# Local attention: a rolled two-tile loop replaced by an unrolled four-tile pipeline

## The edit

The loop is gone: all engines run written-out periods i = -2 to 17. In a period, tile i is scored and exponentiated, tile i-1's probabilities are turned and weighed, tile i+2's k and q are made and rotated, and tile i-2 is projected. Turns of keys, queries and probabilities go to two banks of their own (`ps_t`), so the two `ps_s` banks hold scores only. The 16 source tiles are turned at the start, four to a bank, and `hT` keeps all of them. `kT` keeps all keys (in the memory of `heads_out`). The masks are written by four 64-row by 64-column matmuls instead of two of 128 by 128, and the scores alternate over the same four quadrants. The raising of the norms to a minimum moves from VectorE to GpSimd. Squares now wait for the rotation of the same tile. There are two buffers of probabilities and three of q's inverse norms. Cut to its core:

```diff
-    i = np.arange(P)[:, None]
+    i = np.arange(P)[:, None] % WIN
     slot = np.arange(2 * WIN)[None, :]
-    hidden = (i % WIN < slot - WIN) | (i % WIN > slot)
-    both = np.stack([np.where(hidden | ((i < WIN) & (slot < WIN)), HIDE, 0.0), np.where(hidden, HIDE, 0.0)])
+    hidden = (i < slot - WIN) | (i > slot)
+    both = np.stack([np.where(hidden | (slot < WIN), HIDE, 0.0), np.where(hidden, HIDE, 0.0)])
...
-        hT = sb("hT", [P, 1 + P])
+        hT = sb("hT", [P, 1 + T])
...
+        inv_norm_q = sb("inv_norm_q", [P, 3, FH])
...
-        kT = sb("kT", [P, FH // 2, WIN + P])
+        kT = mem.heads_out[:, :].rearrange("p (j t) -> p j t", t=T)
...
-        probs = sb("probs", [P, FH, SLOTS])
+        probs = sb("probs", [P, 2, FH, SLOTS])
...
-        ps_kT = psum("ps_kT", [P, FH // 2, P])
-        ps_qT = psum("ps_qT", [P, FH // 2, P])
+        ps_t = [psum(f"ps_t{n}", [P, 4, P]) for n in range(2)]
...
-
...
+            def add(x, n):
+                pool.wait_ge(rotated[x], 3 * n + 3)
+                nc.gpsimd.tensor_tensor(straight[x][:, :, :], straight[x][:, :, :], turned[x][:, :, :],
+                                        ALU.add).then_inc(added[x], 1)
...
+            def invert(x, n):
+                pool.wait_ge(norms_ready[x], n + 1)
+                if x == "k":
...
+                nc.gpsimd.tensor_scalar(norms[x][:, :], norms[x][:, :], TINY, None, ALU.max).then_inc(raised[x], 1)
+                pool.wait_ge(raised[x], n + 1)
+                nc.gpsimd.tensor_tensor(out, norms[x][:, :], minus_half[:, :], ALU.pow).then_inc(inverted[x], 1)

...
+            for i in periods:
+                if here(i + 2):
+                    add("k", i + 2)
+                    add("q", i + 2)
+                    invert("k", i + 2)
+                    invert("q", i + 2)
...
+            def turn_src(g):
+                for n in range(TPC):
+                    mm = nc.tensor.transpose(src_banks[g][:, n * P:(n + 1) * P], src[:, g * TPC + n, :], mem.ident[:, :])
+                mm.then_inc(src_turned, 1)
...
+            def make_kq(n):
+                pe.wait_ge(hT_ready, 2 * (n // TPC + 1))
+                for x, out in (("k", ps_k), ("q", ps_q)):
+                    if n:
+                        pe.wait_ge(squared[x], n)
+                    make(x, out[:, :, :].rearrange("p h d -> p (h d)"), n)
...
             def score(i):
                 pe.wait_ge(T_ready["k"], i + 1)
                 pe.wait_ge(T_ready["q"], i + 1)
...
+                if i:
+                    pe.wait_ge(exped, FH * i)
+                else:
+                    pe.wait_ge(hT_ready, 4)
+                rows = [slice(half * FD, (half + 1) * FD) for half in range(2)]
+                for w in range(2):
+                    for half, r in enumerate(rows):
+                        mask = mem.window_masks[r, 1 if i or w else 0, :].unsqueeze(1).broadcast_to([WIN, 4, SLOTS])
+                        nc.tensor.matmul(ps_s[w * WIN:(w + 1) * WIN, half, :, :], mem.ident_bf[r, r], mask,
+                                         start=True, stop=False, skip_group_check=True)
+                for j in range(4):
+                    for w in range(2):
+                        q = slice(w * WIN, (w + 1) * WIN)
+                        skip = WIN if i == 0 and w == 0 else 0
+                        key0 = i * P + (w - 1) * WIN + skip
+                        for half, r in enumerate(rows):
+                            mm = nc.tensor.matmul(ps_s[q, half, j, skip:SLOTS], qT[r, j, q],
+                                                  kT[r, j, key0:key0 + SLOTS - skip], start=False, stop=(j == 3),
                                                   skip_group_check=True)
-                    mm.then_inc(scored, 1)
...
             def turn_probs(i, half):
                 pe.wait_ge(exped, i * FH + 4 * half + 4)
+                if here(i + 1):
+                    pe.wait_ge(T_ready["kq"[half]], i + 2)
                 for j in range(4):
-                    mm = nc.tensor.transpose(ps_s[:, half, j, :], probs[:, 4 * half + j, :], mem.ident[:, :])
...
             def project(n):
                 pe.wait_ge(oT_ready, n + 1)
+                pe.wait_ge(v_ready, min(n + 2, NT))
...
+            pe.wait_ge(first_set, 4)
+            for g in range(GROUPS):
+                turn_src(g)
+            for i in periods:
+                if here(i):
+                    score(i)
+                if here(i - 1):
+                    turn_probs(i - 1, 0)
+                    turn_probs(i - 1, 1)
+                if here(i - 2):
+                    if i - 2 == NT - 1:
+                        pe.wait_ge(result, 2 * NT - 2)
                     project(i - 2)
+                if here(i + 2):
+                    make_kq(i + 2)
+                if here(i - 1):
+                    weigh(i - 1)
+                if here(i + 1):
+                    turn("k", i + 1)
+                    turn("q", i + 1)
+                if here(i):
+                    make_v(i)
+                if here(i - 1):
                     turn_o(i - 1)
...
+            def keep_hT(g):
+                act.wait_ge(src_turned, g + 1)
+                copy(hT[0:half_d, g * CH:(g + 1) * CH], src_banks[g][0:half_d, :], hT_ready)
+                copy(hT[half_d:P, 1 + g * CH:1 + (g + 1) * CH], src_banks[g][half_d:P, :], hT_ready)

             def square(x, n):
-                act.wait_ge(made[x], n + 1)
-                if is_tile(n, -1):
-                    act.wait_ge(summed[x], n)
+                act.wait_ge(rotated[x], 3 * n + 3)
+                if n:
...
+            def exps(i):
+                act.wait_ge(inverted["q"], i + 1)
+                if i >= 2:
+                    act.wait_ge(p_turned, 2 * i - 2)
+                if i:
                     act.wait_ge(sum_inverted, i)
                 for half, heads in enumerate(head_of):
...
+            for i in periods:
+                if here(i - 1):
+                    keep_probs(i - 1, 0)
+                    keep_probs(i - 1, 1)
+                if here(i):
+                    exps(i)
+                if here(i + 2):
+                    square("k", i + 2)
+                if here(i + 1):
+                    keep_k(i + 1)
+                    keep_q(i + 1)
+                if here(i + 2):
+                    square("q", i + 2)
+                if i == -2:
+                    keep_hT(2)
+                    keep_hT(3)
+                if here(i):
+                    keep_v(i)
+                if here(i - 1):
+                    keep_o(i - 1)
...
+            for i in periods:
+                if here(i):
+                    find_max(i, 0)
+                    find_max(i, 1)
+                if here(i - 2):
+                    add(i - 2)
+                if here(i + 1):
+                    scale_k(i + 1)
+                if here(i + 2):
+                    rotate("k", i + 2)
+                    rotate("q", i + 2)
+                if here(i - 1):
+                    divide(i - 1)
+                if here(i + 2):
+                    norm("k", i + 2)
+                    norm("q", i + 2)
+                if i == -1:
+                    scale_tables(2, 4)
```

More of the change, by code:

```diff
@@ L693, in local_attention @@
     hf, half_d = FD // 2, D // 2
+    GROUPS = NT // TPC
     with stage(nc, name) as (ctx, sem):
@@ L702, in local_attention @@
         sin = sb("sin", [P, NT, 2, FD])
-        src_tile = sb("src_tile", [P, D])
-        hT = sb("hT", [P, 1 + P])
+        hT = sb("hT", [P, 1 + T])
+        squares, norms, straight, turned = ({
+            "q": sb(f"{n}_q", shape), "k": sb(f"{n}_k", shape)} for n, shape in (
+                ("squares", [P, FH, FD]), ("norms", [P, FH]),
+                ("straight", [P, FH, FD]), ("turned", [P, FH, FD])))
         minus_half = sb("minus_half", [P, FH])
[L706 to L709, removed]
+        inv_norm_k = sb("inv_norm_k", [P, FH])
+        inv_norm_q = sb("inv_norm_q", [P, 3, FH])
         k_normed = sb("k_normed", [P, FH, FD])
         qT = sb("qT", [P, FH // 2, P])
-        kT = sb("kT", [P, FH // 2, WIN + P])
+        kT = mem.heads_out[:, :].rearrange("p (j t) -> p j t", t=T)
         v = sb("v", [P, 2, INNER])
@@ L768, in local_attention, with here @@
         block = ctx.enter_context(nc.Block())
[L770 to L783, removed]
+        def here(n):
+            return 0 <= n < NT
+        periods = range(-2, NT + 2)
         head_of = [[2 * j + half for j in range(4)] for half in range(2)]
-        def at(x, i):
-            return x[:, bass.ds(i, 1), :].squeeze(1)
+        src_banks = [ps_s[:, 0, :, :].rearrange("p j t -> p (j t)"), ps_s[:, 1, :, :].rearrange("p j t -> p (j t)"),
+                     ps_v[:, :], ps_o[:, :]]
         @block.sync
@@ L796, in after, with shift_own, shift_next @@
                 sp.sem_inc(passed, 1)
-            def shift_own(n, s):
-                if is_tile(n, -1):
+            def shift_own(n):
+                if n:
```

(184 more changed lines are left out.)

97 lines of the change are left out of this document (29 added, 68 removed).

## What the kernel has to compute

```python
h = shift_token(x)                       # second half of the channels comes from the token before
q, k, v = split(h @ wqkv)                # 8 heads of 64
q = l2norm(q) * qs; k = l2norm(k) * ksc
q, k = rotary_xpos(q, k)
# each window of 64 queries sees its own 64 keys and the 64 before
sim = einsum('bhwid,bhwjd->bhwij', bq * 8.0, look_around(bk))
sim = where((i < j) | (i > j + WINDOW) | (j == -1), -max, sim)
o = einsum('bhwij,bhwjd->bhwid', softmax(sim), look_around(bv))
x = x + o @ wo
```

## Where the time went without the edit

| what | value |
|---|---|
| median of 3 runs | 1906.22 us (1905.09 to 1906.4) |
| profiled execution: its own time | 1914.37 us |
| profiled execution: span | 1911.3 us |
| busy share of the span: TensorE, VectorE, ScalarE, GpSimd | 89%, 74%, 67%, 44% |
| mean granted TensorE clock | 0.939 of full speed |
| first scores of the first local attention | in the 5 us from 820 us on |
| first scores of the second local attention | from about 1,070 us on |

### Profiler output for the unedited kernel

How to read it: one execution, slowest core, us unless ns; L and a number is a source line. 1 busy time by engine, 2 the same in 40 slices (tenths; PEclk the granted TensorE clock), 3 DMA queues, 4 the chain that set the end, 5 groups by cost and what they waited for, 6 DMA issues and landing times. The chain is left out here.

```text
span 1911.3 us, 57784 instructions
## 1 busy us (share of the span) xinstructions
PE 1692.6 (89%) x22936; PEld 1051.1 (55%) x22936; DVE 1423.5 (74%) x2884; ACT 1281.1 (67%) x2913; POOL 848.5 (44%) x1296
## 2 busy tenths in 40 slices
PE   3699999999999999489987799965699999999788
PEld 2166666666666664356654466643255555555352
DVE  5599999999999995367655677745588888888343
ACT  3188888888888888167762577723277777777631
POOL 2034444444444344255542555521167666766610
PEclk9599999999999999789998899987599999999987
DMA  3000000000000000401100011102000000000010
GB/s 117 26 15 15 21 21 15 15 15 15 15 17 23 16 2 2 150 18 30 26 21 1 15 31 25 25 3 88 35 23 26 28 28 18 26 28 16 2 38 22
DMA packets 30063, 51.43 MB, mean 27 GB/s; under 512 B 13185, under 2 KB 16755, under 8 KB 29317
## 3 DMA queue, kind: packets, MB, share of 16 engines
q1 hardware_dynamic: 29828, 48.16, 7.8%
HBM read 29.14 MB, written 9.44 MB: 20 GB/s over the span
## 5 line engine op out<-in xcount | busy, mean ns | idle before, releaser
L417 DVE TENSOR_REDUCE mix_part_max<-mix_ps_max 128x1 f32<-128x512 f32 (+3 forms) x1664 | 985.9, 653 | 148.3 <-PE mix_ps_max L304 96.1
L392 ACT ACTIVATE mix_probs<-mix_ps_exp 128x512 f32<-128x512 f32 (+3 forms) x1664 | 830.6, 580 | 175.4 <-PE mix_ps_exp L332 127.6
L304 PE MATMUL mix_ps_max<-mix_KS,mix_QS 72*32 72x512 bf16 (+2 forms) x6656 | 765.1, 380 | 35.8 <-DMA mix_KS<-k_parts 32.2
L332 PE MATMUL mix_ps_exp<-mix_QS,mix_KS 75*32 75x512 bf16 (+3 forms) x6656 | 741.3, 374 | 17.5 <-DMA mix_QS<-mix_m_rows 16.9
L359 PE MATMUL mix_ps_out<-mix_probs,mix_v_head 128*32 128x512 f32 (+3 forms) x3328 | 473.7, 573 | 1.2 <-ACT mix_probs L392 0.9
L304 PEld LDWEIGHTS mix_ps_max<-mix_KS,mix_QS 72*32 72x32 bf16 x6656 | 283.0, 97 | 268.0 <-DVE mix_part_max L417 117.4
L332 PEld LDWEIGHTS mix_ps_exp<-mix_QS,mix_KS 75*32 75x32 bf16 x6656 | 306.0, 98 | 170.6 <-issue 83.8
L235 POOL CAST mix_m_cols<-mix_neg_max 128x4 bf16<-128x4 f32 x128 | 23.8, 186 | 519.3 <-DVE mix_neg_max L423 518.1
L254 POOL TENSOR_TENSOR mix_halves<-mix_outs,mix_lower 64x512 f32<-64x512 f32 x128 | 163.4, 1276 | 10.2
L258 POOL TENSOR_TENSOR heads_out<-mix_halves,mix_lower 32x512 f32<-32x512 f32 x128 | 163.1, 1274 | 10.2
L359 PEld LDWEIGHTS mix_ps_out<-mix_probs,mix_v_head 128*32 128x32 f32 x3328 | 151.3, 112 | 22.9 <-issue 4.1
(11 more groups left out here) (205 smaller groups left out, 2121.4 us busy)
## 6 DMA issues: line engine op xcount, KB each, us to landing
mix_QS<-q_parts SPq DMA_DIRECT2D x96, 96.0 KB
mix_KS<-k_parts SPq DMA_DIRECT2D x96, 96.0 KB
local_v_shift<-local_v SPq DMA_DIRECT2D x62, 128.0 KB, 2.2
mix_QS<-mix_m_rows SPq DMA_DIRECT2D x384, 1.0 KB
q_parts<-proj_parts SPq DMA_DIRECT2D x6, 512.0 KB, 2.7
k_parts<-proj_parts SPq DMA_DIRECT2D x6, 512.0 KB, 3.2
wqkv<-in_wqkv SPq DMA_DIRECT2D x1, 1536.0 KB
xn_kept<-xn SPq DMA_DIRECT2D x1, 1024.0 KB, 4.8
```

The source lines that it names most:

```text
L304: mm = nc.tensor.matmul(out[r, 0:n], QS[0:ROWS, s, i * P + r.start:i * P + r.stop], KS[0:ROWS, s, key0:key0 + n], start=True, stop=not masked)
L332: mm = nc.tensor.matmul(out[r, 0:n], KS[0:KROWS, s, kb * P + r.start:kb * P + r.stop], QS[0:KROWS, s, c * CH + first * P:(c + 1) * CH], st ...
L392: nc.scalar.activation(probs[:, b % PROB_SLOTS, j, first * P:CH], ps_exp[unit_at[u] % EXP_SLOTS][:, 0:(TPC - first) * P], ACT.Exp, scale=S ...
L417: nc.vector.tensor_reduce(part_max[:, g % 2, j, part:part + 1], ps_max[k % MAX_SLOTS][:, 0:n], AX.X, ALU.max).then_inc(max_taken, 1)
```

## On the chip

Faster: a run takes 2.9% less time than it did.

The changed kernel takes 1855.81 us (median of 4 runs, 1850.85 to 1857.55) against 1906.31 us for the kernel before on the same chip. The ratio is 0.971, with a 95% interval from 0.9678 to 0.9742.

A forecast was written before the change was run, and what follows sets the result against it. The order of work, no engine alone, was taken as the bound. 1.8 us for each of 16 tiles gives 29 us a layer, less 4 us nets 25 us, about 50 us for both: 1906 - 50 = 1856 us, range 1825 to 1884 us.

The forecast's parts named there:

- the order of hand-offs between engines: Local attentions before the change: the order of work, no engine alone, was said to set the 11.2 us tile.
- the link that was said to close the old loop: Old tile loop: next scores were said to start only when the last turned probabilities are copied out of shared score banks.
- TensorE's work in the new period: Changed local attentions: TensorE was said to fall to about 9.5 us a tile, short waits still included.
- the start and end of a stage: Each local attention: source turns, their copies and two more part-filled periods at each end were estimated to cost 4 us.
- The new period: Changed local attentions: 9.4 us a tile was predicted, 1.8 us less for each of 16 tiles.
- 8.4 us of VectorE and of ScalarE: Work left per tile: VectorE 11.2 - 2.8 us, ScalarE 11.2 - 2.3 us less 0.5 us of hT copies.
- The gain of the scores: TensorE's masks and scores, 2.7 us for two halves, were expected to take half with four quadrants side by side.
- short waits and imperfect overlap: New period: three engines at 8.4 to 9.5 us wouldn't overlap perfectly, but TensorE's 9.5 us held short waits; 9.4 us taken.
- The sum: Both layers: 29 us a layer from periods, against 4 us for start and end, net 25 us, about 50 us together.
- The way to the other side: Slower case: periods held at 11.4 us plus 4 us of longer start and end, about 1920 us; chance of slower 0.07.
- Fetching code once a tile: Written-out tile code, run once instead of from a loop: fetching it might hold each period at 11.4 us.
- Squares waiting behind rotations: In-order queues of the changed local attentions: squares waiting behind rotations might hold each period at 11.4 us.

## Review

### Why the predicted time was met, though steps of the sum missed

1856 us was predicted and 1855.81 us measured. The direction held, and so did the claim that the order of hand-offs between engines, and no engine alone, set the old period. Four steps did not hold: the link that was said to close the old loop, TensorE's work in the new period (put too high), a new wait that was not foreseen, and the start and end of a stage, put down as a cost. The second and the third nearly cancelled, and the last made up for what the periods fell short. That the time came out within 0.2 us is luck.

| kernel | period, us | time, us | ratio to before (95%) |
|---|---|---|---|
| old order, old scores, loop written out | 11.05 | 1903.61 | 0.997 (0.9935 to 1.0004) |
| old order, four-quadrant scores, written out | 11.06 | 1910.01 | 1.0009 (0.9975 to 1.0043) |
| new order, old scores | 11.09 | 1899.19 | 0.9953 (0.9925 to 0.998) |
| new order, four-quadrant scores: the change | 9.72 | 1855.81 | 0.971 (0.9678 to 0.9742) |
| the change, division ahead of q's rotation | 8.25 | 1817.59 | 0.9508 (0.9464 to 0.9552) |

**Main cause.** The change opened one loop of hand-offs, closed another as long, and shortened that one. In the old order a tile was held by VectorE's queue from the rotation of k to the scaling of k (6.8 us), TensorE's turn (transposition) of k (0.7 us), and ScalarE's copies and squares (3.5 us), for which the next rotation of k waited: 11.06 us in which the scores don't occur. The exponentials lie in the same ScalarE queue, and they and the copies behind them end only 0.1 us before the copy of k starts (892.70 and 892.80 us with four-quadrant scores); but they did not set the period: when GpSimd's add of k was started later and the first negated maxima so took 0.5 us less, the period did not fall, it went to 11.20 us. Shorter scores alone therefore brought nothing (ratio 1.0009), and one more ScalarE copy lengthened the period from 11.06 to 11.56 us.

The new order makes the rotations two tiles ahead and takes from them the wait for the squares. That loop is gone; which of the two opened it, no run shows. In its place stands a loop through TensorE's queue: the turn of q, VectorE's rotation of q and the division behind it, the turn of o, then the scores and the rest of TensorE's work up to the next turn of q. With the old scores it came to 11.09 us, in 1.26 us of which TensorE stood waiting for the division. So the new order alone won 9 us, most of it at the start; that the two loops were equally long was, as far as the runs show, chance. With masks and scores cut from 2.67 to 1.21 us the period fell to 9.72 us. Neither half shortens a period alone; together they take 50.5 us.

**What the bound was.** That no single engine limits the old loop was right. Its link was misread: the prediction had the next scores wait for the last turned probabilities to leave the shared banks. In the trace before, this copy ended at 885.17 + 0.60 = 885.77 us, and the masks of the next scores began at 887.10 us, once TensorE had made k and q:

```profile
885.17 0.60 ACT L995 ACTIVATE local_pT<-local_ps_s 128x512 f32<-128x512 f32 x1
```

The scores were off the path: once they were short, with the order as before, TensorE stood idle 1.67 us a tile and the period stayed.

**The new period.** 9.4 us was predicted, from 8.4 us of VectorE and of ScalarE and 9.5 us of TensorE; 9.72 us was measured. The gain of the scores was sized well (half of 2.7 us predicted, 1.46 us measured). Two other parts missed. TensorE's work was put too high: with the division moved ahead of q's rotation, TensorE ran a period in 8.25 us. Waits of the old loop stayed in the 9.5 us, about 0.7 us a period (TensorE was busy for 93.52 us of 100 us there); where the rest of the difference lies no run shows. And a new wait wasn't seen: the division stood in VectorE's queue behind q's rotation, which waited 1.42 us for TensorE's turn of q, and so TensorE waited 1.25 us for the division. Moving the division took 9.72 - 8.25 = 1.47 us off a period and 38 us off the time. The prediction allowed for short waits and imperfect overlap in general, and named neither size.

**Start and end.** 4 us more a layer were predicted for the source turns and the extra periods. Measured were 4.3 us less at the start and 0.4 us more at the end. The source turns cost little: VectorE's first rotation of k began 806.35 - 801.12 = 5.2 us after the start before, and 804.06 - 799.99 = 4.1 us after it in the changed kernel. In the trace before, VectorE also scaled the rotary tables of 15 tiles (2.14 and 2.22 us) before the first maxima; in the changed one only those of six. TensorE's granted clock differed as well: from 800 to 810 us it was 0.83 of full speed before and 1.00 after, and the two matmuls of the first tile's k took 2.07 us before and 1.12 us after. No run took any of this by itself.

**The sum.** Predicted: 29 - 4 = 25 us a layer. Measured: 15 x 1.55 = 23.3 us from the periods, 4.3 us from the start, less 0.4 us at the end, 27.2 us in the traces of the first layer, and 50.5 / 2 = 25.3 us by the medians. The periods gave less than predicted and the start gave instead of taking.

**The way to the other side.** Fetching code once a tile was feared to cost. The old loop written out took 1903.61 us, ratio 0.997, which shows no cost. Squares waiting behind rotations did not hold the period at 11.4 us either: it was 9.72 us.

### What to carry to other kernels

A wait of 2 us on an engine is no spare time when the engine that ends it waits in turn for this one: follow the hand-offs round until they come back to the same instruction, and add up that loop before sizing a gain. Where a change opens one loop and closes another as long, the period shows nothing of it, and a test of one half alone can call either half useless. After a reordering, look for an instruction that one engine waits for and that stands, in its own engine's queue, behind another that waits for the first engine.

### What the runs showed of the hardware

VectorE was held by GpSimd. In the old order with four-quadrant scores the negated maxima of the first half took 0.66 us and those of the second half 0.16 us; the long one ended as GpSimd's add of k (886.72 us, 1.26 us long) ended. With that add started later, the raising of k's norms to their minimum on VectorE of the norms took 0.82 us in place of 0.17 us, and ended as the add did (at 886.07 and 886.05 us). The Trainium skill, SBUF — State Buffer, section Summary: rules for kernel authors, states that of a VectorE operation with two SBUF inputs and a GpSimd operation that reads SBUF, the second to be issued is blocked until the first has finished; the negated maxima have two such inputs, and the trace agrees. To move the GpSimd work only moved the hold.

Going from the full array to 64 by 64 quadrants cost about 0.1 us at most: in the changed kernel the quadrant masks start 891.96 - 891.38 = 0.58 us after the first of four turns on the full array; with the old scores in the new order, masks on the full array start 897.86 - 897.37 = 0.49 us after it.

TensorE's granted clock was 1.00 of full speed from 840 to 940 us before, after, with the division moved ahead, and in the old order with four-quadrant scores. In that order it was 0.98 with GpSimd's add of k started later and 0.95 with one ScalarE copy made twice, where TensorE was busy for 81.32 and 81.10 us of the 100 us and waited about 2 us in each period. So part of what these two kernels lose is clock: with the copy made twice, periods in full clock took 11.56 us, and those in which the clock fell took 12.34 us (as from 865.9 to 878.3 us, with 0.83 from 870 to 880 us).
